# Two sequences through attention and mixture layers on Trainium2: interleaved top-k rounds, reordered first loads, values copied by DMA, new beat order

**Trace summary.** How to read it: one execution, slowest core, us unless ns; L and a number is a source line. 1 busy time by engine, 2 the same in 40 slices (tenths; PEclk the granted TensorE clock), 3 DMA queues, 4 the chain that set the end, 5 groups by cost and what they waited for, 6 DMA issues and landing times.

```text
span 224.0 us, 4207 instructions; the slowest of 8 cores (219.0 to 224.0 us)
## 1 busy us (share of the span) xinstructions
PE 186.1 (83%) x1564; PEld 154.1 (69%) x1564; DVE 149.4 (67%) x440; ACT 128.4 (57%) x287; POOL 61.8 (28%) x73
## 2 busy tenths in 40 slices
PE   3456659999779797897977877966999999998994
PEld 3323246866568585686856675854999999988994
DVE  2516577668672778828697166577859888888742
ACT  3207438747548967389672883517655628446850
POOL 0452207915422023230233740211402204003400
PEclk9958876999999999999999999999699999999999
DMA  5999996000000000000000045000000000000001
GB/s 96 278 310 287 344 342 226 0 0 3 0 0 3 0 3 0 0 3 0 6 0 0 3 132 243 4 0 0 1 3 0 3 0 0 1 3 0 4 0 47
DMA packets 4611, 13.13 MB, mean 59 GB/s; under 512 B 317, under 2 KB 3183, under 8 KB 4207
## 3 DMA queue, kind: packets, MB, share of 16 engines
q1 hardware_dynamic: 3727, 8.20, 11.3%
q0 software_dynamic: 432, 3.58, 5.0%
q10 hardware_dynamic: 432, 1.08, 2.0%
HBM read 12.60 MB, written 0.26 MB: 57 GB/s over the span
## 4 chain that ended last, share of the span: by engine, by line
PE 43%; DVE 28%; ACT 16%; issue 6%; DMA 5%; DVEq 1%; SPq 0%; POOL 0%; ACTq 0%
PE ps L894 32%; PE ps L901 6%; DMA wqkv<-in_wqkv 5%; DVE bufB L615 4%; PE ps L897 4%; DVE top L615 4%; DVE qk_n L732 3%; ACT bufB L511 3%; DVE fast L848 3%; ACT qkT L502 2%; ACT bufA L484 2%; DVE bufB L610 2%; ACT ge L542 1%; ACT L544 1%; ACT L542 1%
## 5 line engine op out<-in xcount | busy, mean ns | idle before, releaser
L365 POOL TENSOR_TENSOR bufA<-bufB,tab_sin 128x512 f32<-128x512 f32 x16 | 22.4, 1408 | 60.1 <-DVE qk_n L733 32.7
L576 ACT ACTIVATE qkT<-ps,small 128x256 f32<-128x256 f32 x64 | 25.7, 472 | 14.9 <-PE ps L894 14.7
L894 PE MATMUL ps<-m_w,qkT 128*128 128x128 f32 x256 | 32.3, 280 | 1.0 <-DVE fast L848 1.0
L894 PEld LDWEIGHTS ps<-m_w,qkT 128*128 128x128 f32 x256 | 30.5, 195 | 1.8 <-issue 0.9
L894 PE MATMUL ps<-x_hi,m_w_hi 128*128 128x256 f32 x64 | 19.7, 307 | 0.8 <-ACT qkT L576 0.8
L894 PE MATMUL ps<-wqkv,hT 128*128 128x512 f32 x24 | 14.5, 746 | 5.9 <-DMA wqkv<-in_wqkv 5.9
L897 PE MATMUL ps<-ident,bufB 128*128 128x128 f32 x104 | 15.4, 280 | 3.9 <-ACT bufB L511 2.3
L732 DVE TENSOR_REDUCE qk_n<-bufA 128x16 f32<-128x1024 f32 x8 | 9.7, 1216 | 12.9 <-ACT bufA L484 12.9
L894 PE MATMUL ps<-x_hi,m_w_lo 128*128 128x256 f32 x64 | 17.9, 280 | 0.0
L894 PE MATMUL ps<-x_lo,m_w_hi 128*128 128x256 f32 x64 | 17.9, 280 | 0.0
L484 ACT ACTIVATE bufA<-ps 128x1024 f32<-128x1024 f32 x8 | 8.2, 1022 | 13.9 <-PE ps L894 13.9
(11 more groups left out here) (207 smaller groups left out, 445.4 us busy)
## 6 DMA issues: line engine op xcount, KB each, us to landing
m_w<-in_m_w SPq DMA_DIRECT2D x2, 2048.0 KB, 16.1
m_w_hi<-in_m_w POOLq DMA_DIRECT2D x1, 2048.0 KB, 22.9
wqkv<-in_wqkv SPq DMA_DIRECT2D x1, 768.0 KB, 12.0
qkT<-in_wqkv SPq DMA_DIRECT2D x1, 768.0 KB, 21.4
wqkv_hi<-in_wqkv POOLq DMA_DIRECT2D x1, 768.0 KB, 17.9
bufC<-in_w SPq DMA_DIRECT2D x1, 684.0 KB, 14.0
w_hi<-in_w POOLq DMA_DIRECT2D x1, 684.0 KB, 9.7
tables<-in_tables ACTq DMA_DIRECT2D x1, 512.0 KB, 7.5
```

The source lines that it names most:

```text
L365: return nc.gpsimd.tensor_tensor(bufA[:, j, hs].rearrange("p h (a n) -> p h a n", a=2), halves[:, :, ::-1], tab, ALU.mult)
L576: last = nc.scalar.activation(hbuf[:, s, a % 2, 2 * t + i, :], bank[:, 1 - t, S * i:S * (i + 1)], ACT.Relu, bias=m_b1[:, a, 2 * t + i:2 * ...
L894: return nc.tensor.matmul(out, a, b, start=start, stop=stop, skip_group_check=shared)
```

**Timings so far.**

- median of 3 runs: 224.33 us (223.09 to 225.06)
- profiled execution, its own time: 225.77 us
- its span on the slowest core (core 7): 224.0 us
- spans of the cores: 219.0 to 224.0 us
- busy PE, DVE, ACT, POOL: 186.1, 149.4, 128.4, 61.8 us
- chain by engine: PE, DVE, ACT, DMA: 43%, 28%, 16%, 5%
- DMA rate, first six slices of 5.6 us: 96, 278, 310, 287, 344, 342 GB/s
- TensorE idle between 140 and 165 us: 4.0 of 25 us

**Reference program.**

```python
# x: 16 sequences of 256 tokens of 128 features, float32
xn = layernorm(x)
x = x + fast_weight_attention(xn) + local_layers(xn)
xn = layernorm(x)
x = x + selected_attention(xn) + mixture(xn)

def local_layers(x):                      # twice
    q, k, v = split(shift_token(x) @ wqkv)          # 8 heads of 64
    q, k = rotary_xpos(l2norm(q) * qs, l2norm(k) * ksc)
    # windows of 64: each looks at its own and the one before
    x = x + local_attention(q, k, v) @ wo
    h = layernorm(shift_token(x)) @ w1 + b1; a, g = split(h)
    x = x + (a * gelu(g)) @ w2 + b2

def selected_attention(x):                # one head of 128
    Q, K, V = x @ Wq + bq, x @ Wk + bk, x @ Wv + bv
    raw = Q @ K.T * scale                 # 256 x 256
    w_attn = softmax(causal(raw)) @ V
    c_attn = softmax(Q @ mean4(K).T * scale) @ mean4(V)
    sparse = zeros; sparse[top 64 of each row] = their values of raw
    s_attn = softmax(sparse) @ V
    return (w_attn + c_attn + s_attn) / 3 @ Wo + bo

def mixture(x):                           # 8 experts, top 2, hidden 512
    h = relu(x @ w1[e] + b1[e]); out = h @ w2[e] + b2[e]
    return sum over e of combine[:, e] * out
```

**Patch.** The eight selection rounds were four beats for each tile; now each of eight beats does one round for both tiles of a sequence, MAX8 of both and then MATCH_REPLACE8 of both, and each waits only for its own tile's last step. On SyncE's queue the first load is cut into the part for q and k and the part for v; the first sequence's input comes first, then the q and k part, then the second input. `small` moves from ScalarE's queue to SyncE's. The `vmix` copies, eight on ScalarE, become DMA copies from `v` within SBUF, issued by SyncE; the last is issued behind the load of `m_w2`. The strings of `TURNS` are new on all four engines; the strand `w` of GpSimd has 10, 2 and 3 splits together where it had 7, 2, 1 and 5.

```diff
--- before.py
+++ after.py
@@ -30,7 +30,6 @@
 COMP, TOP_K = 4, 64
 SC = S // COMP
 ROUNDS = TOP_K // 8
-TOP_PARTS = 4
 BIG = 3.0e38
 LN_EXP = "natural_log_exp_and_others"
 LN_SCALE = 2.0 ** 16
@@ -59,9 +58,8 @@
 MAIN = ([("start", 0, 0), ("turn_x", 0, 0)] + [beat for l in range(DEPTH) for beat in layer_beats(l)]
         + [("x1", 0, 0), ("y", 0, 0), ("project", 0, 0), ("compress", 0, 0)])
 
-ATTENTION = ([("scores", 0, t) for t in range(TILES)]
-             + [(name, t, k) for t in range(TILES)
-                for name, k in [("top", k) for k in range(TOP_PARTS)] + [("sparse", 0), ("soft", 0), ("mix", 0), ("turn_w", 0)]]
+ATTENTION = ([("scores", 0, t) for t in range(TILES)] + [("top", 0, r) for r in range(ROUNDS)]
+             + [(name, t, 0) for t in range(TILES) for name in ("sparse", "soft", "mix", "turn_w")]
              + [("attend", 0, 0), ("attend_out", 0, 0)])
 
 MIXTURE = ([("route", 0, 0), ("up", 0, 0), ("combine", 0, 0), ("up", 0, 1), ("turn_comb", 0, 0), ("up", 1, 0),
@@ -81,10 +79,10 @@
            "m": (0, MIXTURE), "n": (1, MIXTURE), "w": (0, SPLITS)}
 
@@ TURNS: the four strings of the order, one letter a beat, are new @@
 TURNS = {
...
 }
 
 
@@ -246,7 +244,7 @@
         EXPERT_OUT, MISC = 2, 3
 
 
-        load_names = "ident tables fast small wqkv0 wqkv1 wqkv1_hi wo w1 w1_hi w2 m_w1 m_w1_hi m_w2 m_b2".split()
+        load_names = "ident tables fast small wqk0 wv0 vmix0 vmix1 wqkv1 wqkv1_hi wo w1 w1_hi w2 m_w1 m_w1_hi m_w2 m_b2".split()
         x_loaded = [sem(f"x{s}_loaded") for s in range(SLOTS)]
         loaded = {n: sem(f"{n}_loaded") for n in load_names}
         stored = sem("stored")
@@ -310,10 +308,12 @@
 
             xv = x_d.rearrange("b (t p) d -> b p t d", p=P)
             ov = out_d.rearrange("b (t p) d -> b p t d", p=P)
-            for s in slots:
-                sp.dma_start(x0[:, TILES * s:TILES * (s + 1)], xv[s]).then_inc(x_loaded[s], 16)
-            load("wqkv0", wqkv0[:], w["wqkv"][0])
+            sp.dma_start(x0[:, 0:TILES], xv[0]).then_inc(x_loaded[0], 16)
+            load("wqk0", wqkv0[:, 0:2 * INNER], w["wqkv"][0][:, 0:2 * INNER])
+            sp.dma_start(x0[:, TILES:2 * TILES], xv[1]).then_inc(x_loaded[1], 16)
             load("fast", fast[:], w["fast"])
+            load("wv0", wqkv0[:, 2 * INNER:], w["wqkv"][0][:, 2 * INNER:])
+            load("small", small[:], w["small"])
             load("wo", wo[:], w["wo"].rearrange("l (j p) n -> p l j n", p=P))
             load("w1", w1, w["w1"])
             for c, (o, n) in enumerate(CH):
@@ -322,8 +322,21 @@
             load("m_w1", m_w1, w["m_w1"])
             load("m_b2", m_b2[:], w["m_b2"])
 
+            def mix_values(l, s):
+
+                if l > 0:
+                    sp.wait_ge(gs["o_done"][s], unit(l - 1, 1))
+                for t in tiles:
+                    sp.wait_ge(gs["v_ready"][s], unit(l, t))
+                    r = slice(64 * (1 - t), 64 * (2 - t))
+                    sp.dma_start(vmix[r, s], v[r, s, t]).then_inc(loaded[f"vmix{s}"], 16)
+
+            for s in slots:
+                mix_values(0, s)
+            mix_values(1, 0)
             sp.wait_ge(weights_split, len(SPLITS))
             load("m_w2", m_w2[:], w["m_w2"])
+            mix_values(1, 1)
             for s in slots:
                 sp.wait_ge(g["out_ready"], s + 1)
                 sp.dma_start(ov[s], y_out[:, TILES * s:TILES * (s + 1)]).then_inc(stored, 16)
@@ -431,7 +444,6 @@
         def _(act):
             act.dma_start(ident[:], w["ident"]).then_inc(loaded["ident"], 16)
             act.dma_start(tables[:], w["tables"]).then_inc(loaded["tables"], 16)
-            act.dma_start(small[:], w["small"]).then_inc(loaded["small"], 16)
             nc.scalar.preload_act_table_set(LN_EXP)
             act.wait_ge(memsets_done, 1)
             n_link = 0
@@ -491,9 +503,7 @@
                 if name == "v":
                     act.wait_ge(gs["v_done"][s], unit(a, t))
                     by_heads = bank[:, t, :].rearrange("p (h n) -> p h n", n=DIM_HEAD)
-                    nc.scalar.copy(v[:, s, t, :, 0:DIM_HEAD], by_heads)
-                    r = slice(64 * (1 - t), 64 * (2 - t))
-                    nc.scalar.copy(vmix[r, s, :, 0:DIM_HEAD], by_heads[r]).then_inc(gs["v_ready"][s], 1)
+                    nc.scalar.copy(v[:, s, t, :, 0:DIM_HEAD], by_heads).then_inc(gs["v_ready"][s], 1)
                 if name == "turn":
                     if (s, a, t) == (1, 0, 0):
 
@@ -599,12 +609,18 @@
         def _(dve):
             n_link = 0
 
-            def link(ins):
+            found, replaced = {}, {}
+
+            def linked(ins):
 
                 nonlocal n_link
                 n_link += 1
                 ins.then_inc(dve_link, 1)
-                dve.wait_ge(dve_link, n_link)
+                return n_link
+
+            def link(ins):
+
+                dve.wait_ge(dve_link, linked(ins))
 
             def vt(out, a, b, op):
                 return nc.vector.tensor_tensor(out, a, b, op)
@@ -618,7 +634,6 @@
             nc.vector.memset(third[:, 0:2], 1.0 / 3.0)
             nc.vector.memset(third[:, 2:3], 1.0 / (3.0 * COMP))
             nc.vector.memset(v[:, :, :, :, DIM_HEAD:].rearrange("p s t h n -> p (s t h) n"), 1.0)
-            nc.vector.memset(vmix[:, :, :, DIM_HEAD:].rearrange("p s h n -> p (s h) n"), 1.0)
             nc.vector.memset(ln_root[:], 0.5 * math.log(LN_SCALE)).then_inc(memsets_done, 1)
 
             dve.wait_ge(memsets_done, 1)
@@ -850,23 +865,28 @@
                     last.then_inc(g["out_ready"] if a == EXPERTS - 1 else gs["acc_done"][s], 1)
                 if name == "top":
 
-                    j, part = TILES * s + a, t
-                    if part == 0:
-                        dve.wait_ge(gs["raw_ready"][s], a + 1)
-                    for r in range(ROUNDS // TOP_PARTS * part, ROUNDS // TOP_PARTS * (part + 1)):
-                        src = raw[j][:, 0:S] if r == 0 else wrk[j]
-                        link(after_wait(nc.vector.max, top8[:, j], src))
+                    r, both = t, [TILES * s + i for i in tiles]
+                    for i, u in enumerate(both):
                         if r == 0:
-                            nc.vector.tensor_scalar(nmax[:, j, 0:1], top8[:, j, 0:1], 0.0, -1.0, ALU.max, ALU.mult)
-                        last = after_wait(nc.vector.match_replace, wrk[j], top8[:, j], src, -BIG)
+                            dve.wait_ge(gs["raw_ready"][s], i + 1)
+                        else:
+                            dve.wait_ge(dve_link, replaced[u])
+                        found[u] = linked(after_wait(nc.vector.max, top8[:, u], raw[u][:, 0:S] if r == 0 else wrk[u]))
+                    for i, u in enumerate(both):
+                        dve.wait_ge(dve_link, found[u])
+                        if r == 0:
+                            nc.vector.tensor_scalar(nmax[:, u, 0:1], top8[:, u, 0:1], 0.0, -1.0, ALU.max, ALU.mult)
+                        last = after_wait(nc.vector.match_replace, wrk[u], top8[:, u], raw[u][:, 0:S] if r == 0 else wrk[u], -BIG)
                         if r < ROUNDS - 1:
-                            link(last)
-                    if part == TOP_PARTS - 1:
-                        last.then_inc(gs["top_ready"][s], 1)
-                        dve.wait_ge(gs["cm_ready"][s], a + 1)
-                        nc.vector.tensor_reduce(nmax[:, j, 1:2], csc[j][:, 0:P * (a + 1)], AX_X, ALU.max, negate=True)
-                        nc.vector.tensor_reduce(nmax[:, j, 2:3], raw[j][:, S:], AX_X, ALU.max, negate=True
-                                                ).then_inc(gs["cmax_ready"][s], 1)
+                            replaced[u] = linked(last)
+                        else:
+                            last.then_inc(gs["top_ready"][s], 1)
+                    if r == ROUNDS - 1:
+                        for i, u in enumerate(both):
+                            dve.wait_ge(gs["cm_ready"][s], i + 1)
+                            nc.vector.tensor_reduce(nmax[:, u, 1:2], csc[u][:, 0:P * (i + 1)], AX_X, ALU.max, negate=True)
+                            nc.vector.tensor_reduce(nmax[:, u, 2:3], raw[u][:, S:], AX_X, ALU.max, negate=True
+                                                    ).then_inc(gs["cmax_ready"][s], 1)
                 if name == "mix":
 
                     j, n = TILES * s + a, P * (a + 1)
@@ -958,7 +978,7 @@
                 if name == "qk":
                     if t == 0:
                         if a == 0:
-                            pe.wait_ge(loaded["wqkv0"], 16)
+                            pe.wait_ge(loaded["wqk0"], 16)
                             pe.wait_ge(g["hT_ready"], s + 1)
                             pe.wait_ge(g["xT_ready"], s + 1)
                             if s == 1:
@@ -984,6 +1004,7 @@
                         pe.wait_ge(gs["qn_ready"][s], unit(a, 0))
                     n = slice(2 * INNER, 3 * INNER)
                     if a == 0:
+                        pe.wait_ge(loaded["wv0"], 16)
```

(6 more changed lines are left out.)

**Estimate beforehand.** It named three limits: TensorE's wait for first weights, ScalarE's straddling copies, and linked selection rounds, with TensorE busy in the late mixture. 224.3 - 3 - 1.5 - 1.5 = 218.3 us, range 214.5 to 222.5 us.

**After the run.** The edit saved 3.2% of the run time.

The changed kernel takes 216.88 us (median of 4 runs, 216.65 to 217.49), the kernel before in the same comparison 224.38 us (223.09 to 225.06). The ratio is 0.968, with a 95% interval of 0.963 to 0.972: 7.5 us less. All times leave disturbed runs out, which leaves two for the kernel with the rounds linked, and so no interval, and three for that with five rounds.

What follows compares the result with a forecast made beforehand.

Steps and rivals of the forecast that it cites:

- the start: First projection's wait for weights: about 866 KB less comes first, 3.1 us at 278 GB/s; 3 us counted, as later loads had slack.
- the straddling copies: ScalarE's copies ahead of each layer's next stage: four pairs, about 1.1 us each; 1.5 of 4.6 us counted, VectorE working beside.
- the selection rounds: VectorE's MAX8 rounds, two tiles interleaved: some 0.2 us saved per round, 6 us over 32 rounds, 1.5 us counted.
- The new order: Order of beats in all stages: can lose or add a microsecond or two in any, not costed beat by beat.
- The other part: Late mixture: TensorE busy 15.00 of 15.00 us between 180 and 195 us, so most of the rounds' saving is off the path.
- The idle time that is left between 140 and 165 us: TensorE's idle time, 4.0 us between 140 and 165 us: mostly what the rounds can still win, 1.5 us counted.
- The strongest way to a slower kernel: Second sequence's last attention may wait for straddling copies behind the 2048 KB load: some 4 us beyond the gains, 228 us.

**Why the prediction was right, and where a step was off.**

The forecast was 218.3 us in a range of 214.5 to 222.5, from 224.3 less 3 us for the start, 1.5 us for the straddling copies and 1.5 us for the selection rounds. The new order stood in the sum at nothing. The kernel took 216.88 us, 7.5 us less than before, where 6.0 were forecast. Stages are told below by two steps of VectorE, as medians over the eight cores of a profiled execution ("the median core"): hT is its copy after the output projection of a layer's attention, xT the sum that ends a layer. The first hT is that of the first sequence's first layer, the last hT and xT those of the second sequence's second layer.

**The main cause.** The gain has two halves of about the same size, and a small rest. The new load order, put alone into the old kernel, gave 2.6 us (221.55 for 224.19); taken out of the changed kernel, it cost 3.4 us (220.27 for 216.88). The DMA copies on top of the loads gave 0.6 us in the stages where all cores agree, and 1.2 us in times whose intervals overlap. The selection rounds and the new order together gave the other 3.5 us (220.34 to 216.88), and neither does it alone: the new order with the rounds linked as before took 228.0 us, and VectorE work shortened by as much in the old order, by leaving out three of eight rounds, took 219.41 us. How the order's part divides among the strings of the four engines isn't shown. That the total came within 1.5 us is in part luck: rounds and order gave 3.5 us where 1.5 were counted, while the start and the copies were counted somewhat too high.

**The start: right on the wait, wrong on the slack behind it.** The step said that 866 KB less come ahead of the weights for q and k, so that they land 3.1 us sooner, and that 3 us stay, as the later loads had slack. On the slowest core the projection started at 10.01 instead of 13.82 us, on the median core at 9.8 instead of 12.2, and it no longer waits for weights but for ScalarE's copy of its input. It had a second part that the step left out: the four matmuls took 1.95 us, at a granted clock of 1.00 (2.4 GHz), and 3.53 us before, when the granted clock was 0.56 over them, for the most part at the level of 1.2 GHz. Ahead of them TensorE stood idle for 1.32 us in the new kernel and 5.91 us in the old one. The Trainium skill, in "TensorE: Matmul & The Clock Gate", Part 1, says that the clock stands at 1.2 GHz when idle and goes to 2.4 GHz with activity; the trace agrees for the 5.91 us gap, in which the granted clock fell from 1.00 to 0.50. With added matmuls in that gap the projection of the old kernel took 1.88 us, though the kernel gained nothing by it (225.30 for 224.19 us): they lasted longer than the wait, and the granted clock fell to half later on.

The slack wasn't there. With the new loads alone the median core ended the projection 4.1 us sooner and kept 2.4 us to the end. The second input, now behind the q and k weights, reached VectorE 2.1 us later (9.9 for 7.8 us), so that the second sequence's transposes, next on TensorE, started only 2.3 us sooner. With the copies added, the chain of waits that ends last goes through the landing of that input. From the first hT on nothing more was lost. In the changed kernel TensorE waits 3.15 us ahead of the same transposes, on every core. It does so with the old loads too, so that this is the new order's: ScalarE's step of that normalisation stands behind its work on the first projection (1.02 and 0.58 us). No run puts the second input back in front, so how much of the loss it holds is read from the timeline only.

**The copies: too large.** The step counted 1.5 of the 4.6 us for which ScalarE made the straddling copies, with the doubt that VectorE works beside them and ends near the same time. Measured are 0.3 us between the first hT and the last (88.6 for 88.9) and 0.3 us behind the last xT, so the doubt was right and the count should have followed it.

**The rounds: the term was mis-sized twice.** Per round 0.2 us were forecast, 6 us of VectorE in all. Measured are 1.12 - 0.72 = 0.40 us, 12.8 us for the 32. The gap behind each linked instruction (0.10 us) was counted, but not that two independent instructions overlap: a MAX8 alone takes 0.43 us, two in a row 0.74 us. The Trainium skill, in "VectorE: DVE Perf Modes", section "The DRAIN you can't avoid", says for eight tensor copies that a semaphore behind each costs nothing extra; for these instructions the measurement differs, with the same instructions and the waits put back costing 11.2 us of the kernel's time, 10.1 of them in the stages where the rounds stand.

The other part, that TensorE bounds the late mixture so that little of this is seen, held: from the second sequence's last xT to the end the kernel before took 58.0 us, the changed one 56.6, and the old order with shortened selection 56.7 with a chain of which TensorE holds over 95%. What the step missed lies ahead of that. From the last hT to the last xT of the second sequence the time fell from 14.4 to 12.1 us in the median core. At full clock it fell from 13.6 to 12.1. With the rounds linked the new order takes 13.7 there, so these 1.5 us are the short rounds', which stand between the small steps of that layer on VectorE. The rest is clock: five of eight cores of the kernel before fell to half speed in this stage, and none of the changed one. And the new order brought the second sequence to its last hT 1.4 us sooner than the old order did with the same loads and copies (141.6 for 143.0): it takes 86.3 instead of 88.6 us from the first hT on, and gives 0.6 us back ahead of that (55.1 for 54.5). "The idle time that is left between 140 and 165 us" was the right place to look; it was 4.0 us in the kernel before and is 1.7 us after, and the 1.5 us counted there were too few.

**That a busy TensorE hides VectorE is no property of the stage, but of the order.** TensorE was shown busy for 15.00 of 15.00 us from 180 to 195 us, and yet the chain of waits of the kernel before goes through the selection for a third of 160 to 210 us. In the old order this was nearly a tie: it stood 1.4 us above the 56.6 us of the changed kernel, whose chain is TensorE's alone between 160 and 210 us. The new order puts all rounds of a sequence together; with the old round time it takes 65.1 us for the same stretch, 8.5 us above that. So the value of the short rounds is 1.5 us or 10 us, depending on the order around them.

**The strongest way to a slower kernel did happen, but small.** The forecast named the last straddling copies, as they stand behind the 2048 KB load, and put 4 us on it. On the slowest core they were issued at 125.1 and 125.6 us and landed 10.2 us later, at 135.8, and the matmuls that read them started at 136.86 us without a wait. But on three of the other cores TensorE waited 0.32, 0.57 and 0.61 us for them, as here on core 4:

```profile
136.45 0.24 PE L914 MATMUL ps<-vmix,bufC 128*64 128x65 f32 x1 [0.61 <-DMA vmix<-v]
```

These three cores take 86.7 to 87.0 us from the first hT to the last, where four others take 86.3; so it cost some 0.4 to 0.7 us there.

**What to carry to other kernels.**

Price a change of order together with the changes that it was laid out for: here the new order with the old round time took 228.0 us, 7.7 us more than the old order with the same loads and copies. Where an engine is shown as fully busy and the chain of waits still goes through another, the two are tied, and shortening the other gains only up to the first one's bound; look for the rest in the stages ahead. When a load is moved ahead, ask what now comes behind it: by the timeline the second input took back nearly half of the earlier start. And chains of dependent small instructions on VectorE are worth pairing with independent ones: 36% of a round's time went in the waits and the missing overlap.

**What the runs showed of the hardware.**

Two independent MAX8 of 128x256 in a row take 0.74 us, one 0.43 us. A MATCH_REPLACE8 starts 0.39 us behind the one before it when what it waits for is done (170.52 - 170.13 us), with the value load between them.

A DMA copy of `vmix` within SBUF landed in 2.2 us on an otherwise idle queue, in 8.0 to 10.4 us behind a 2048 KB load (all eight cores of the kernel after), and in 10.6 to 15.0 us among the loads of the start (core 6).

The clock of the first projection isn't settled by the gap ahead of it. Two cores of the same execution of the kernel after, first core 0 and then core 1:

```profile
9.96 3.44 PE L914 MATMUL ps<-wqkv,hT 128*128 128x512 f32 x4 [1.32 <-ACT xT L472]
```

```profile
9.32 1.95 PE L914 MATMUL ps<-wqkv,hT 128*128 128x512 f32 x4 [1.32 <-ACT xT L472]
```

Both had the same gap of 1.32 us. Cores 0 and 4 ran the projection near half speed, the six others at full speed. They already differed ahead of the gap, in the last pair of transposes, here again core 0 and then core 1:

```profile
8.01 0.63 PE L917 MATMUL ps<-ident,xn 128*128 128x128 f32 x2
```

```profile
7.61 0.38 PE L917 MATMUL ps<-ident,xn 128*128 128x128 f32 x2
```

The pair took 0.63 us on cores 0 and 4, 0.58 on core 6 and 0.38 on the five others. So it looks as if TensorE wasn't yet at full speed on the two, and not as if it fell in the gap. The granted clock doesn't show it: it reads 1.00 from 9.9 to 13.4 us on core 0, which four matmuls in 3.44 us don't fit. The time is kept whole: with a projection 1.5 us longer, these two cores have their first hT at 56.7 us, where five of the others have it at 54.5 to 55.1. They end at 212.3 us, those five at 209.4 to 210.4, and the sixth, whose granted clock fell to 0.50 in the second layer, at 212.7.
